# Row maxima turned on VectorE, a few passages in another order, and the last group's attention by quarters of the queries

## The diff under test

The maxima of the first 14 half groups are turned by VectorE (a block transpose of 32x32 blocks in SBUF) instead of TensorE with a copy out of a bank; eight small DMAs instead of two write the rows. The last group (16 steps) goes by quarters: a step takes two tiles of keys for 256 queries, with eight score matmuls and eight products of 256 columns instead of four and four of 512; its maxima are turned on TensorE by quarters as well. 300 of the 364 later maxima are spread over the first 98 steps and the last 64 over 23 more (MAX_STEPS from 116 to 121). Two of four late projections move into the last two units of the zones; strips, evacuations and the copy of the last zone sum move in their queues.

```diff
-MAX_STEPS = 116
+QUARTERS_FROM, QUARTER_STEPS = ALL_STEPS - 2 * TB, TB // 2
+MAX_STEPS, PACE_STEPS = 121, 98
...
 def max_slots(s):
+    own = GJ * 2 * TB
     def up_to(n):
-        return 4 * LEAD + min(4 * (QUADS - LEAD), -(-n * 4 * (QUADS - LEAD) // MAX_STEPS))
+        if n <= PACE_STEPS:
+            return GJ * LEAD - (-n * (GJ * (QUADS - LEAD) - own) // PACE_STEPS)
+        return GJ * QUADS - own + min(own, -(-(n - PACE_STEPS) * own // (MAX_STEPS - PACE_STEPS)))
...
-HEADS_AT = (MAX_STEPS + 4, MAX_STEPS + 5, ALL_STEPS - 3)
+HEADS_AT = (MAX_STEPS + 2, MAX_STEPS + 3, MAX_STEPS + 4)
-STRIP_BANK = (0, 0, 1, 1)
+STRIP_BANK = (0, 0, 7, 1)
...
 # sync, max_rows
-                sp.wait_ge(slot_read, SLOT_OF["half", hx] + 1)
-                for part, row in ((max_hl[0:16], MAX_ROW), (max_hl[16:32], MAX_ROW + 1)):
...
+                sp.wait_ge(turned, hx + 1)
+                for part in range(2):
...
+                    for a in range(P // QUAD):
+                        rows = slice(QUAD * a + 16 * part, QUAD * a + 16 * (part + 1))
+                        sp.dma_start(dst[:, :, QUAD * a:QUAD * (a + 1)],
+                                     max_turned[rows, half, :].bitcast(F32)).then_inc(qmax_in, 16)
...
 # vector
-            def max_out(hx):
-                dve.wait_ge(half_made, hx + 1)
-                nc.vector.tensor_copy(max_hl[:, hx % 2, :], ps[0:32, SLOT_BANK[SLOT_OF["half", hx]], 0:P]).then_inc(slot_read, 1)
+            def turn_half(hx):
+                dve.wait_ge(neg_done, hx + 1)
+                if hx >= 2:
+                    dve.wait_ge(qmax_in, half_in(hx - 2))
+                nc.vector.transpose(max_turned[:, hx % 2, :].bitcast(F32),
+                                    neg_max[:, hx % 2, :].bitcast(F32)).then_inc(turned, 1)
...
 # tensor, before the zones
             project(10)
             project(11)
+            pe.wait_ge(wbc_done, 1)
+            strip_rows(2)
...
             first(0)
-            pe.wait_ge(wbc_done, 1)
+            pe.wait_ge(strip_out, 3)
             first(1)
-            strip_rows(2)
+            pe.wait_ge(slot_read, GJ)
+            start_sum(0)
+            strip_rows(3)
             pe.wait_ge(gelu_done, 1)
             first(2)
-            strip_rows(3)
...
 # tensor, the quarter steps
+            def scores(n, pair):
+                if n < QUARTERS_FROM:
+                    score(n, 2 * pair)
+                    score(n, 2 * pair + 1)
+                    return
+                buf = (GROUPS - 1) % KQ_BUFS
+                for u in range(2):
+                    q, st = quarter_tile(n, u)
+                    for k in (2 * pair, 2 * pair + 1):
+                        rows = strip(PLACE[k])
+                        last = mm(ps[:, k, u * QB:(u + 1) * QB], Ks[buf][rows, st * P:(st + 1) * P],
+                                  Qs[buf][rows, q * QB:(q + 1) * QB], start=True, stop=True, skip_group_check=True)
...
+            def quarter_v(n, par):
+                for u in range(2):
+                    q, st = quarter_tile(n, u)
+                    for k in range(GJ):
+                        j = PLACE[k]
+                        last = mm(ps[QUAD * j:QUAD * (j + 1), B_PV, q % 2 * QB:(q % 2 + 1) * QB], Vg[:, par, st, j // 2, :],
+                                  E[:, n % 2, k, u * QB:(u + 1) * QB], start=(st == 0), stop=(st == TB - 1),
+                                  skip_group_check=True)
...
 # tensor, the zones: late projections
+                if n >= UNITS - 2:
+                    project(EARLY + n - (UNITS - 2))
...
-            project(EARLY)
+            project(EARLY + 2)
             pe.wait_ge(z_out, CHUNKS)
             score(0, 2)
             score(0, 3)
-            project(EARLY + 1)
```

More of the change, by code:

```diff
@@ L60 @@
 QUADS = 2 * GROUPS * TB
+QB = BANK // 2
 KQ_OWN, KQ_BUFS = 3, 5
@@ L69 @@
 LATE = PROJECTIONS - EARLY
-SLOTS = 2 * ALL_UNITS + 2 * GROUPS + LATE
-MAX_STEPS = 116
+SLOTS = 2 * ALL_UNITS + LATE + 4
+QUARTERS_FROM, QUARTER_STEPS = ALL_STEPS - 2 * TB, TB // 2
+TURN_BEHIND = [TB * (h + 1) + 2 if TB * (h + 1) + 2 < LEAD else TB * (h + 1) for h in range(2 * GROUPS - 2)]
+MAX_STEPS, PACE_STEPS = 121, 98
 NB = BANK // QUAD
@@ L97, in lead_ring @@
     n = (GJ * (t - 1) + k) // LEAD_BANKS
-    return (4, 5, 2, 3) if n < 22 else (4, 5, 3, 0) if n < 26 else (4, 5, 0, 1)
+    return (4, 5, 2, 3) if n < 22 else (4, 5, 3, 0) if n < 26 else (4, 5, 0, 1) if n < UNITS - 2 else (4, 5, 6, 7)
 def max_slots(s):
+    own = GJ * 2 * TB
     def up_to(n):
-        return 4 * LEAD + min(4 * (QUADS - LEAD), -(-n * 4 * (QUADS - LEAD) // MAX_STEPS))
+        if n <= PACE_STEPS:
+            return GJ * LEAD - (-n * (GJ * (QUADS - LEAD) - own) // PACE_STEPS)
+        return GJ * QUADS - own + min(own, -(-(n - PACE_STEPS) * own // (MAX_STEPS - PACE_STEPS)))
     return [divmod(x, 4) for x in range(up_to(s), up_to(s + 1))]
-LATE_BEHIND = [(LEAD - 1, GJ - 1)] * 2 + [max_slots(s)[-1] for s in range(LATE - 2)]
+LATE_BEHIND = [lead_slots(UNITS - 2)[-1]] + [(LEAD - 1, GJ - 1)] * 2 + [max_slots(0)[-1]]
+QUARTER_ENDS = [(QUADS - 2 * TB + 4 * q + 3, GJ - 1) for q in range(4)]
+QUARTER_BEHIND = [(t + 1, k) for t, k in QUARTER_ENDS[:3]]
 def ring_tables():
@@ L118, in ring_tables @@
             users.append(((t, k), lead_ring(t, k)))
-            if k == GJ - 1 and t % 8 == 2 and t > 2:
-                users.append((("half", t // 8 - 1), lead_ring(t, k)))
+            if (t, k) in QUARTER_BEHIND:
+                users.append((("quarter", QUARTER_BEHIND.index((t, k))), RING))
             users += [(("project", EARLY + i), RING) for i in range(LATE) if LATE_BEHIND[i] == (t, k)]
-    users.append((("half", 2 * GROUPS - 1), RING))
+    users.append((("quarter", 3), RING))
     slots, banks, before, last = {}, [], [], {}
@@ L353, in max_rows, with quarter_rows @@
                 i, half = hx // 2, hx % 2
-                sp.wait_ge(slot_read, SLOT_OF["half", hx] + 1)
-                for part, row in ((max_hl[0:16], MAX_ROW), (max_hl[16:32], MAX_ROW + 1)):
-                    dst = Qs[i % KQ_BUFS][row:P:QUAD, half * BANK:(half + 1) * BANK].bitcast(F32)
-                    sp.dma_start(dst.rearrange("j (t c) -> j t c", c=P), part[:, half, :].bitcast(F32)).then_inc(qmax_in, 16)
-                sp.wait_ge(qmax_in, 32 * (hx + 1))
+                sp.wait_ge(turned, hx + 1)
+                for part in range(2):
+                    dst = Qs[i % KQ_BUFS][MAX_ROW + part:P:QUAD, half * BANK:(half + 1) * BANK].bitcast(F32)
+                    dst = dst.rearrange("j (t c) -> j t c", c=P)
+                    for a in range(P // QUAD):
+                        rows = slice(QUAD * a + 16 * part, QUAD * a + 16 * (part + 1))
+                        sp.dma_start(dst[:, :, QUAD * a:QUAD * (a + 1)],
+                                     max_turned[rows, half, :].bitcast(F32)).then_inc(qmax_in, 16)
+                sp.wait_ge(qmax_in, half_in(hx))
+                sp.sem_inc(sp_waited, 1)
+            def quarter_rows(q):
+                sp.wait_ge(slot_read, SLOT_OF["quarter", q] + 1)
+                for part in range(2):
+                    dst = Qs[(GROUPS - 1) % KQ_BUFS][MAX_ROW + part:P:QUAD, q * QB:(q + 1) * QB].bitcast(F32)
+                    sp.dma_start(dst.rearrange("j (t c) -> j t c", c=P),
+                                 max_hl[8 * part:8 * (part + 1), q, :].bitcast(F32)).then_inc(qmax_in, 16)
+                sp.wait_ge(qmax_in, half_in(2 * GROUPS - 2 + q))
                 sp.sem_inc(sp_waited, 1)
@@ L401, in _ @@
                 kq_load(i)
-            for hx in range(9, 2 * GROUPS):
+            for hx in range(9, 2 * GROUPS - 2):
                 max_rows(hx)
+            for q in range(4):
+                quarter_rows(q)
             for k, c in enumerate(TAIL_ORDER):
@@ L542, in _ @@
                 for t, k in max_slots(s - 1) if s else ():
-                    if t % TB == TB - 1 and k == GJ - 1:
+                    if t % TB == TB - 1 and k == GJ - 1 and t < QUADS - 2 * TB:
                         half_negate(t // TB)
+                    if (t, k) in QUARTER_ENDS:
+                        quarter_negate(QUARTER_ENDS.index((t, k)))
                 if s % TB == 3 and s > TB:
@@ L669, in _ @@
             wb_zone_high(0)
+            strip_evacuate(2)
             for n in range(UNITS):
                 gelu(n)
-                if n < 2:
-                    strip_evacuate(2 + n)
+                if n == 0:
+                    values_out(3)
+                if n == 1:
+                    strip_evacuate(3)
                 if n in LOW_AT:
@@ L681, in _, with exps @@
             nc.scalar.activation(lt[:, 6:7], eps[:], ACT.Exp).then_inc(warm, 1)
-            sums_copy(CHUNKS - 1)
-            def exps(n, par):
-                for jj in range(2):
+            def exps(n, par, pairs=(0, 1)):
+                for jj in pairs:
                     act.wait_ge(st_done[jj], 2 * n + 2)
@@ L708, in evacuate, with evacuate_quarter @@
```

(108 more changed lines are left out.)

72 lines of the change are left out of this document (43 added, 29 removed).

## What the kernel has to compute

```python
xn = layernorm(x)                                    # x: 2 x 1024 x 128
q, k = rope(xn @ Wq.T), rope(xn @ Wk.T)              # 16 subheads of 8
probs = softmax(q @ k.T)                             # 1024 x 1024, per subhead
diff = probs[:, :, 0] - lam * probs[:, :, 1]         # two subheads make a head
attn = rmsnorm(diff @ v) * (1 - LAMBDA_INIT) @ Wo.T  # v: 8 heads of 16
for e in top_3_zones_of_8:                           # chosen per batch element
    ffn += gelu(xn @ Wa[e]) @ Wb[e] * w[e]
out = x + attn + (xn + ffn)
```

## Baseline

| what | value |
|---|---|
| median of 3 runs | 452.85 us (451.19 to 453.15) |
| profiled execution, its time | 452.07 us |
| profiled execution, its span | 449.6 us |
| TensorE matmul (PE) busy | 428.0 us, 95% |
| VectorE (DVE) busy | 378.2 us, 84% |
| ScalarE (ACT) busy | 341.7 us, 76% |
| GpSimd (POOL) busy | 126.1 us, 28% |
| chain that ended last, by engine | PE 71%, ACT 11%, issue 8%, DVE 8% |

### Its profile

How to read it: one execution, slowest core, us unless ns; L and a number is a source line. 1 busy time by engine, 2 the same in 40 slices (tenths; PEclk the granted TensorE clock), 3 DMA queues, 4 the chain that set the end, 5 groups by cost and what they waited for, 6 DMA issues and landing times.

```text
span 449.6 us, 7258 instructions
## 1 busy us (share of the span) xinstructions
PE 428.0 (95%) x2610; PEld 186.6 (41%) x2610; DVE 378.2 (84%) x720; ACT 341.7 (76%) x452; POOL 126.1 (28%) x145
## 2 busy tenths in 40 slices
PE   8889999999999899999999999999999999999986
PEld 6556655666564333333333333333333333332235
DVE  4976999999998889999999999898999998995235
ACT  2777555655554689889988888888899989899972
POOL 4257998878863500010010010010010000000000
PEclk9989999999999999999999999999999999999999
DMA  8636661300000060020002020000000000000003
GB/s 283 261 93 200 196 238 50 121 23 2 1 0 3 0 234 3 3 94 3 1 1 95 4 95 1 1 1 3 1 4 0 3 1 1 1 3 3 1 0 93
DMA packets 11725, 23.86 MB, mean 53 GB/s; under 512 B 1226, under 2 KB 5962, under 8 KB 11434
## 3 DMA queue, kind: packets, MB, share of 16 engines
q1 hardware_dynamic: 10952, 22.55, 14.8%
q10 hardware_dynamic: 738, 0.86, 0.6%
HBM read 14.49 MB, written 8.65 MB: 51 GB/s over the span
## 4 chain that ended last, share of the span: by engine, by line
PE 71%; ACT 11%; issue 8%; DVE 8%; DMA 1%; ACTq 0%
PE ps L1191 20%; PE ps L1074 17%; PE ps L1184 10%; ACT E L689 9%; DVE part_max L788 4%; PE ps L1151 4%; PE ps L998 4%; PE ps L1000 3%; PE ps L999 3%; PE ps L1152 2%; PE ps L1153 2%; DMA w_in<-in_wqkv 1%; PE ps L1177 1%; PE ps L1266 1%; PE ps L1275 1%
## 5 line engine op out<-in xcount | busy, mean ns | idle before, releaser
L788 DVE TENSOR_REDUCE part_max<-ps 128x1 f32<-128x512 f32 x512 | 319.1, 679 | 33.4 <-PE ps L1074 29.1
L689 ACT ACTIVATE E<-ps 128x1024 f32<-128x1024 f32 x256 | 245.4, 1027 | 35.5 <-PE ps L1184 34.5
L1191 PE MATMUL ps<-E,Vg 128*32 128x512 f32 x1024 | 136.4, 605 | 1.2 <-ACT E L689 1.1
L1074 PE MATMUL ps<-K,Q 32*128 32x512 f32 x384 | 110.0, 476 | 1.4 <-DVE part_max L788 0.6
L1184 PE MATMUL ps<-Q,K 32*128 32x512 f32 x384 | 88.1, 480 | 5.5 <-ACT E L689 3.1
L1074 PEld LDWEIGHTS ps<-K,Q 32*128 32x128 f32 x384 | 45.7, 182 | 89.1 <-DVE part_max L788 80.1
L483 POOL TENSOR_TENSOR hL<-h,hH 128x512 fp32r<-128x512 f32 x48 | 61.2, 1282 | 11.5 <-ACT hH L658 11.4
L656 ACT ACTIVATE h<-ps 128x512 f32<-128x512 f32 x48 | 28.6, 596 | 31.9 <-PE ps L1000 22.5
L1184 PEld LDWEIGHTS ps<-Q,K 32*128 32x128 f32 x384 | 36.8, 182 | 35.4 <-ACT E L689 31.5
L534 POOL TENSOR_TENSOR U<-AT,rsum 128x256 f32<-128x256 f32 x15 | 9.3, 622 | 144.1 <-DVE rsum L916 144.1
L1074 PE MATMUL ps<-xnL,xnH 32*128 32x512 f32 x128 | 43.9, 461 | 0.5 <-DVE part_max L788 0.4
(11 more groups left out here) (150 smaller groups left out, 356.1 us busy)
## 6 DMA issues: line engine op xcount, KB each, us to landing
K<-k_scr SPq DMA_DIRECT2D x5, 512.0 KB, 3.8
Q<-q_scr SPq DMA_DIRECT2D x5, 512.0 KB, 4.7
tab<-in_tables SPq DMA_DIRECT2D x2, 1024.0 KB, 10.5
wa_raw<-in_wa SPq DMA_DIRECT2D x6, 256.0 KB, 2.8
wb_raw<-in_wb SPq DMA_DIRECT2D x6, 256.0 KB, 3.1
X<-in_x SPq DMA_DIRECT2D x2, 512.0 KB, 6.5
k_scr<-V SPq DMA_DIRECT2D x2, 512.0 KB, 11.4
q_scr<-Q SPq DMA_DIRECT2D x2, 512.0 KB, 12.6
```

Source lines behind the costliest of these rows:

```text
L689: nc.scalar.activation(E[:, par, 2 * jj:2 * jj + 2, :].rearrange("p j t -> p (j t)"), ps[:, 2 * jj:2 * jj + 2, :].rearrange("p j t -> p (j ...
L788: nc.vector.tensor_reduce(part_max[:, tile // FC % 2, j * FC + tile % FC, sh:sh + 1], ps[:, SLOT_BANK[x], :], AX.X, ALU.max).then_inc(slot ...
L1074: mm(ps[:, SLOT_BANK[x], :], Qs[g % KQ_BUFS][strip(j), tile % TB * P:(tile % TB + 1) * P], Ks[g % KQ_BUFS][strip(j), sh * BANK:(sh + 1) * ...
L1191: last = mm(ps[QUAD * j:QUAD * (j + 1), B_PV, :], Vg[:, par, st, j // 2, :], E[:, s % 2, k, :], start=(st == 0), stop=(st == TB - 1), skip ...
```

## Timing with the edit

Change in run time: -2.8%.

The kernel after takes 439.33 us (438.4 to 441.06, 4 runs) against 452.02 us (450.93 to 453.15, 4 runs) of the kernel before: a ratio of 0.9724, 95% interval 0.9681 to 0.9766, or 12.7 us less. The forecast was 447 us with 441 to 452.5.

The account below looks back on a forecast made before the run. The prediction took VectorE and TensorE's queue behind it to set the middle steps, with TensorE as full as ScalarE once the maxima end. It summed 5.5 + 2 + 1.5 - 3 = 6 us saved: 447 us, range 441 to 452.5.

Parts of the forecast that it names:

- the turnings: Attention: 14 turnings of maxima move from TensorE to VectorE without a bank, estimated 0.15 us each, 2 us saved.
- the quarter steps: Last group: 16 steps issue twice as many matmuls of half the width, estimated 0.2 us each, 3 us lost.
- The feared way to 457 us: Last group: half-width matmuls do not overlap, a step takes 2.7 us, not 2.1; slower by over 0.5% had chance 0.14.
- the pacing: Attention: the same maxima over 121 steps instead of 116, 4 to 8 us saved, estimated 5.5.
- the reordered passages: Start of zones and attention: two strips and two projections move off these places, estimated 1.5 us saved.
- the tail: After the last product: TensorE's own work, which stays as it was.

## Looking back

### Why the forecast had the direction right and the size wrong

The forecast was 447 us, 6 us saved, in a range of 441 to 452.5 us. The kernel takes 439.33 us, 12.7 us less than before. The direction was right; the saving was twice the forecast, and the time lies below the range.

**Main cause, and the term that was mis-sized most: the turnings.** Moving 14 turnings of maxima (transpositions) from TensorE, and from the ring of three PSUM banks that the maxima go round, to VectorE was priced at 0.15 us each, 2 us in all. It is worth 5 us, the largest single part by the traces. With TensorE's turnings put back beside VectorE's, the kernel with full-width halves and even pacing went from 442.40 to 447.41 us, though this added only 0.28 us of TensorE and 0.14 us of VectorE a turning. Those two medians are from two chips; the traces of the two kernels, neither with a spell at the lower clock, differ by 5.2 us from the first gelu on, and with the move made alone the stretches outside the spells gave 5.1 us. The forecast named the ring slot, but put the price at half of TensorE's 0.28 us. In a stretch where TensorE is busy 97% of the time and three banks go round, the turning's price is what a fourth maximum costs: steps with three maxima took 2.12 us, with a turning as well 2.53 us, and with four maxima 2.52 us. The trace of the kernel before held these numbers. The cause is the place in TensorE's queue and in the ring, not VectorE's time: 24 extra block transposes of 0.185 us, about 0.3 us of busy time a turning, cost only 0.5 us over steps 8 to 97, against 3.2 us for the turnings on the ring. Which of the two, the queue or the bank, weighs more was not separated; the timeline shows both, 0.43 us of idle ScalarE and 0.35 us of wait for the bank.

The Trainium skill, "VectorE: DVE Perf Modes", section "The three transpose paths", says that TensorE's transpose lands in PSUM while VectorE's turns only 32x32 blocks and lands in SBUF. The traces agree: TensorE's turning of 0.28 us was followed by VectorE's copy of 0.27 us out of a bank, and VectorE's own turning takes 0.20 us with no bank.

**Wrong: the quarter steps.** In the last group twice as many matmuls of half the width were to cost 0.2 us in each of 16 steps, 3 us. They cost 0.35 us by the medians (442.40 us with halves, 442.75 us with quarters, at the same pacing; the runs of both spread by more) and 0.6 us by the traces, of which 0.1 us lies in the 16 steps and the rest ahead of them, where one turning more is on TensorE. TensorE's busy time for the products of 11.5 steps is 12.4 us in 184 records of 256 columns and 12.3 us in 92 records of 512; for the scores of 11 steps 9.2 and 9.1 us. The second round of weights isn't seen beside the matmuls that run. The feared way to 457 us, that half-width matmuls would not overlap in the array, is refuted by the same rows. (Its sum also left out the 3.5 us that the forecast itself gave to turnings and passages.)

The Trainium skill, "TensorE: Matmul & The Clock Gate", section "The mechanism", says that a weight load overlaps matmuls in flight where the row group differs. The trace of the scores, which use two strips of rows in turn, agrees: 88 loads with a mean of 183 ns instead of 44 add 0.1 us to TensorE's busy time.

**About right: the pacing.** The change spreads 364 maxima as 3.06 a step for 98 steps and 2.8 for 23, instead of 3.14 for 116. It was estimated at 5.5 us in a bracket of 4 to 8. Measured: 3.4 us by the medians (442.75 to 439.33 us), 4.3 us by the traces in steps 8 to 97 (198.4 to 194.1 us), where steps with four or more maxima fell from 23 to 12 of 90 and each costs some 0.4 us more than one with three. That part was right: 0.03 to 0.06 us had been put on each of the first 98 steps (which makes 2.9 to 5.9 us, not the 2.5 to 5.5 that went into the sum), and it was 0.05 us. The miss lies behind them, where 1.5 to 3 us more were expected and 0.2 us came (67.2 to 67.0 us): steps 98 to 115 saved 1.0 us instead of 2 to 3.5, and the twelve steps behind them, which now hold maxima in part, lost 0.8 us.

**Right in kind, too small: the reordered passages.** Strips and projections that move were priced at 1.5 us. By the traces they give 1.2 us in steps 0 to 7 (20.3 to 19.1 us), 0.5 us in the zones (105.8 to 105.3 us) and 0.9 us ahead of the first gelu (15.9 to 15.0 us from the same instruction on ScalarE near 20 us): 2.6 us. The medians give more, 5.0 us when they are added to the turnings and 4.9 us alone (a ratio of 0.9873, with an interval of 0.98 to 0.9946). At a mean clock of 1.0 two runs lie only 2.7 us apart, so that the rest of it goes with the clock (alone, the mean over its runs was 0.995, against 0.989 of the kernel before on that chip); why the passages would raise the granted clock was not tested.

**Missing: TensorE's clock.** No term of the forecast had it. The profile of the kernel before has a spell at 1.2 GHz from 30 us on (granted clock 0.66 over 5 us), after TensorE had been busy 3.50 of 5 us. It costs 1.3 us: from the same instruction to the first gelu the kernel before takes 9.31 us, and another kernel with the same instructions up to there, and without the spell, 7.99 us. That other kernel had been busy 3.51 of 5 us ahead of that place, so the spell does not follow from the busy share alone. The kernel after has none in its profile, and TensorE was busy 4.45 of 5 us ahead of that place. But it is no fixed gain: the mean clocks of the kernel after in its four runs were 1.0, 0.996, 0.992 and 0.995, 0.9958 on average, and in seven runs of the kernel before 0.987 to 0.999, 0.9934 on average. As the one spell in the profile of the kernel before takes its mean clock to 0.996 and costs 1.3 us, this makes an estimated 0.8 us in the medians, seen and not isolated by an experiment.

**Right: the tail.** The 16.6 us after the last exponential were to stay, as TensorE's own work; they are 16.6 us after as before.

Together, by the traces: 5.1 us for the turnings, 4.5 for the pacing, 2.6 for the passages, less 0.6 for the quarters, and 1.3 of clock in the profiled pair make 12.9 us, against 13.0 us between the two spans.

### What to carry to other kernels

Before pricing an instruction that is moved off a full engine or out of a shared ring of banks, sort the periods of the loop by whether they hold it: the difference of the means (here 0.41 us) comes near its price (0.36 us a turning when nine of them left these steps), while its own length (0.28 us) falls short of it, and half of that length, which the forecast took, by more than a factor of two. Small work that needs no bank can go to an engine and a path outside the ring, here even one that is itself busy 93% of the time. Splitting independent matmuls that already overlap into halves can be nearly free, as the 0.1 us over 16 steps shows; here it let the last group's maxima come later. When two medians differ by a few microseconds, compare runs of the same mean clock, and compare traces from the same instruction on: of 2.1 us between two first gelus 0.7 us was there before the spell to which it would all have been put down.

### What the runs showed of the hardware that was not expected

- Matmuls of 256 columns in distinct strips fill TensorE as well as those of 512: 0.067 us of busy time a record (12.4 / 184) against 0.134 us (12.3 / 92), for 128x32 weights.
- Where the granted clock fell to the lower level in the middle of a kernel, TensorE had not stood still for long: it was busy 3.50 of 5 us ahead of one spell and 2.95 of 4 us ahead of another. The same stretch of the same instructions ran at 1.2 GHz in one execution and at 2.4 GHz in another, with 3.50 and 3.51 of 5 us busy ahead of it. Steps 0 and 1 of the attention under such a spell took 3.95 us a step in one profile, against 3.28 us without it and with the same order of passages. The kernel with the turnings alone spread by 5 us over its runs, from 444.1 us at a mean clock of 1.0 to 449.44 us at 0.985.
- Eight small DMAs instead of two for each half group's rows cost nothing that the traces show: steps 8 to 97 with three maxima take 2.13 us with them and 2.12 us without.
